# A pre-norm transformer layer on 8 cores: where Wf's casting transfers and one tile's transposes stand in the start phase

## The diff under test

Wf's four transfers are no longer issued ahead of the slots, behind the wait for 18 casts of VectorE. GpSimd now issues two of them in slot 3 and two in slot 4, each behind its softmax scaling of that slot and behind a wait for the reload of V tile 0 (s_vl[0]). The first output chain waits for the two transfers of its half only, and the second for the other two. Tile 4's transposes on TensorE move from slot 2 to slot 3, and their eviction on VectorE from slot 3 to slot 4.

```diff
@@ gpsimd
-                    g.wait_ge(s_castd, 18)
-                    for q in range(4):
-                        weight(q, wf, wf_in, q)
                     for n in range(LAST):
                         if 0 <= n - 1 < NS:
...
                                 ALU.mult).then_inc(s_sc, 1)
+                        if n in (3, 4):
+
+                            g.wait_ge(s_vl[0], 16)
+                            for q in range(2 * (n - 3), 2 * (n - 3) + 2):
+                                weight(q, wf, wf_in, q)
                         m = 4 if n == 1 else tile_at(n, -18)
@@ tensor, out_chain
-                        if k == 0:
-                            for q in range(4):
-                                t.wait_ge(s_w[q], 16)
+                        if m == 0:
+                            t.wait_ge(s_w[2 * half], 16)
+                            t.wait_ge(s_w[2 * half + 1], 16)
@@ tensor, slots
-                        m = tile_at(n, -14)
+                        m = {2: None, 3: 4}.get(n, tile_at(n, -14))
                         if m is not None:
                             transposes(m)
@@ vector, slots
-                        m = tile_at(n, -13)
+                        m = {3: None, 4: 4}.get(n, tile_at(n, -13))
                         if m is not None and m >= 4:
                             evict_t(m)
```

## The computation

```python
def _L0_attn_ref(x, Wq, Wk, Wv, Wfc):
    Q = (x @ Wq.T).reshape(b, s, 16, 64)
    K = (x @ Wk.T).reshape(b, s, 16, 64)
    V = (x @ Wv.T).reshape(b, s, 16, 64)
    scores = jnp.einsum('bshd,bstd->bsht', Q, K) / math.sqrt(64)
    attn = jax.nn.softmax(scores, axis=-1)
    out = jnp.einsum('bsht,bstd->bshd', attn, V).reshape(b, s, 1024)
    return out @ Wfc.T

def _L0_ffn_ref(x, w_gate, w_up, w_down):
    # wg, wu, wd: the int32 weights times 1/127
    gate = jnp.einsum('bsd,hd->bsh', x, wg)
    up = jnp.einsum('bsd,hd->bsh', x, wu)
    return jnp.einsum('bsh,dh->bsd', silu(gate) * up, wd)

x = x + _L0_attn_ref(_layernorm(x), Wq, Wk, Wv, Wfc)
x = x + _L0_ffn_ref(_layernorm(x), w_gate, w_up, w_down)
```

## Where the time went without the edit

| | us |
|---|---|
| median of 3 runs | 1564.23 |
| lowest run | 1563.07 |
| profiled execution: device time | 1564.18 |
| profiled execution: span of the slowest core (7) | 1562.4 |
| spans of cores 0 to 3 | 1560.4, 1558.3, 1560.7, 1558.3 |
| spans of cores 4 to 7 | 1562.0, 1562.2, 1561.3, 1562.4 |
| TensorE busy (97% of the span) | 1522.6 |
| TensorE busy in 56 to 73 us, core 7 (granted clock 0.80) | 10.74 |
| TensorE busy in 73 to 92 us, core 7 (granted clock 0.91) | 10.63 |
| TensorE busy in 73 to 92 us, core 3 (granted clock 1.00) | 14.55 |
| TensorE busy in 92 to 124 us, core 7 | 32.00 |

### Profiler output for the unedited kernel

The page is one execution under the profiler, slowest core; times in us unless marked ns, Lnnn a source line. Parts: engine busy times, 40 slices in busy tenths (PEclk is TensorE's granted clock), DMA queues, the critical chain, the costliest instruction groups (busy, mean ns, idle before and its releaser), DMA issues.

```text
span 1562.4 us, 25969 instructions; the slowest of 8 cores (1558.3 to 1562.4 us)
## 1 busy us (share of the span) xinstructions
PE 1522.6 (97%) x8832; PEld 813.7 (52%) x8832; DVE 616.8 (39%) x1078; ACT 571.8 (37%) x1350; POOL 415.6 (27%) x535
## 2 busy tenths in 40 slices
PE   5689999999999999999999999999999999999999
PEld 2357777777777644444444444444444444444444
DVE  4478887888888763111111112111111111111111
ACT  5478888888888852001101101101101100110110
POOL 2247878788787754000000000000000000000000
PEclk9999999999999999999999999999999999999999
DMA  9968887878789697530022013013004004002001
GB/s 264 217 132 149 159 167 143 177 146 169 152 153 190 140 268 244 129 109 13 1 71 64 1 41 95 0 41 95 1 28 108 0 14 122 1 14 91 5 0 55
DMA packets 203615, 155.01 MB, mean 99 GB/s; under 512 B 171040, under 2 KB 171040, under 8 KB 202336
## 3 DMA queue, kind: packets, MB, share of 16 engines
q1 hardware_dynamic: 197888, 123.75, 31.4%
q0 software_dynamic: 5600, 29.60, 10.8%
HBM read 115.34 MB, written 69.21 MB: 118 GB/s over the span
## 4 chain that ended last, share of the span: by engine, by line
PE 93%; DMA 4%; ACT 1%; issue 1%; DVE 0%; SPq 0%; POOL 0%; DVEq 0%; ACTq 0%; POOLq 0%
PE pQ L606 21%; PE pQ L526 13%; PE pS L632 11%; PE pT L613 10%; PE pV L613 10%; PE pO L555 7%; PE pV L539 7%; PE pP L632 5%; PE pO L632 5%; PE pP L584 2%; PE pS L570 2%; DMA arena<-wk 1%; DMA arena<-wq 1%; DMA d_v<-arena 1%; DMA arena<-wv 1%; PE pT L503 1%
## 5 line engine op out<-in xcount | busy, mean ns | idle before, releaser
L752 ACT ACTIVATE sg<-pQ 128x512 bf16<-128x512 f32 x185 | 110.5, 597 | 812.8 <-PE pQ L606 812.8
L606 PE MATMUL pQ<-arena 128*128 128x512 bf16 x1536 | 362.8, 379 | 0.2 <-issue 0.2
L606 PEld LDWEIGHTS pQ<-arena 128*128 128x128 bf16 x1536 | 149.7, 98 | 179.0 <-issue 0.3
L526 PE MATMUL pQ<-arena 128*128 128x256 bf16 x1792 | 213.9, 273 | 0.0
L613 PE MATMUL pV<-arena 128*128 128x512 bf16 x768 | 181.4, 379 | 0.0
L613 PE MATMUL pT<-arena 128*128 128x512 bf16 x768 | 181.4, 379 | 0.0
L526 PEld LDWEIGHTS pQ<-arena 128*128 128x128 bf16 x1792 | 170.6, 98 | 17.7
L710 ACT ACTIVATE arena<-pQ 64x512 bf16<-64x512 f32 x256 | 151.7, 592 | 48.5 <-PE pQ L526 34.1
L632 PE MATMUL pS<-arena 128*128 128x512 bf16 x768 | 168.4, 379 | 0.0
L472 POOL TENSOR_TENSOR arena<-arena,rc 128x512 bf16<-128x512 bf16 x128 | 133.1, 1040 | 122.1 <-DVE rc L904 102.0
L862 DVE TENSOR_TENSOR arena<-sg,pT 128x512 bf16<-128x512 bf16 x93 | 64.0, 688 | 251.8 <-PE pT L613 251.8
(11 more groups left out here) (61 smaller groups left out, 1168.7 us busy)
## 6 DMA issues: line engine op xcount, KB each, us to landing
arena<-x SPq DMA_DIRECT2D x32, 512.0 KB, 6.6
d_x<-arena SPq DMA_DIRECT2D x32, 512.0 KB, 5.8
arena<-d_x SPq DMA_DIRECT2D x24, 512.0 KB, 8.0
y<-arena SPq DMA_DIRECT2D x24, 512.0 KB, 2.6
d_v<-arena SPq DMA_DIRECT2D x64, 128.0 KB, 5.3
arena<-d_v SPq DMA_DIRECT2D x32, 256.0 KB, 8.7
d_xn<-arena POOLq DMA_DIRECT2D x32, 256.0 KB, 6.9
d_wg<-wg POOLq DMA_DIRECT2D x24, 256.0 KB, 7.7
```

The source lines that it names most:

```text
L526: mm = t.matmul(pQ[u % 2][:, 256 * half:256 * (half + 1)], w[:, at_:at_ + 128], xnT[:, j * 512 + par * 256:j * 512 + par * 256 + 256], sta ...
L606: mm = t.matmul(pG[h % 2][:], wg[h][:, j * 128:(j + 1) * 128], x2T[s % 2][:, j * 512:(j + 1) * 512], start=(j == 0), stop=(j == 7))
L752: a.activation(sg[i % 2][:], pG[i % 2][:], AF.Silu, bias=0.0, scale=DEQ).then_inc(s_sl, 1)
```

## On the chip

Change in run time: +0.57%.

The changed kernel took 1572.61 us (median of 4 runs, 1571.63 to 1573.22) against 1564.23 us before: a ratio of 1.0057 with a 95% interval of 1.0032 to 1.0081. It is slower by about 8 us, inside 2%, and outside the predicted range of 1556.5 to 1564.5 us. The profiled execution took 1572.84 us, and its spans are 1567.1, 1567.1, 1571.0, 1567.5, 1568.9, 1570.5, 1568.5 and 1566.9 us on cores 0 to 7.

The account below looks back on a forecast made before the run. TensorE hardly idles from 92 us, so only the start phase counts: 3.9 plus 1.3 us gained, less 0.3 for transposes and 0 to 2 on some cores, about 4.2 us: 1560.0 us, range 1556.5 to 1564.5.

Parts of the forecast that it names:

- the freed store and the vanished wait in slot 3: Start phase: tile 0's store lands near 65 to 67 us, its reload near 70 to 72 us; values matmul gains 3.9 us.
- moving the transposes costs next to nothing: Slots 2 and 3: tile 4's moved transposes fit mostly into waits for ScalarE's evictions; 0.3 us taken off the gain.
- the deadline of tile 1's store: Slot 7: its values matmul wants the store and reload of V tile 1 near 88 us.
- 0 to 2 us for the store beside Wf: Before slot 7: Wf's transfers run beside tile 1's store and reload, costing some cores 0 to 2 us.
- The scenario named for a slower end: Tile 1's store stretched by 10 us, Wf late; slots 7 to 9 idle 8 us, clock falls: 1568 us.
- the clock's term: Start phase: without the reload wait TensorE's clock stays up, V chain 1.89 us instead of 3.20 us: 1.3 us gained.
- The 5.2 us: Start phase: most that could be gained, 3.9 us of reload wait plus 1.3 us of clock.

## Afterwards

### Why the prediction was wrong

**Main cause.** The change moved Wf's four casting transfers from beside the store of V tile 0 to beside the store of V tile 1, and the second store is wanted more urgently. From its issue to that of its reload it took 18.1 us on average instead of 6.1 us. ScalarE's eviction of V tile 3 in slot 6 reuses the buffer which that store reads, and waited 7.0 to 8.8 us for it on every core. The first Q chain of slot 8 began at 99.1 us on average instead of 91.7 us, and on seven cores the rest took as long as before. With Wf's transfers left out the same store took 4.4 us, the wait was gone, and slot 8 began 10.2 us earlier on average (88.9 us against 99.1 us). With two of the four transfers the store took 11.9 us and the wait 1.2 to 2.2 us.

**Right: the freed store and the vanished wait in slot 3.** It was forecast that the store of tile 0, freed of Wf, would land near 65 to 67 us and the first values matmul would follow its V chain at once. It landed at about 64 us on the slowest core, having taken 3.5 us on average instead of 12.5 us, and the matmul at 74.57 us on the slowest core had no idle time. By the V chain of slot 5 that core was 2.4 us ahead (80.36 us against 82.75 us before).

**Right: moving the transposes costs next to nothing.** Moved alone they gave a ratio of 0.9980 (0.9954 to 1.0005). With only Wf moved, slot 8 began at 99.1 us on average, as with both moved.

**Wrong: the deadline of tile 1's store.** The prediction took the reload for slot 7's values matmul, near 88 us, as the first thing to want that store. The wait in the V eviction comes a slot earlier: `if half == 0 and m >= 2: a.wait_ge(s_vst[m % 2], ...)`, tile 3 waiting for tile 1, reached at about 83 us. The prediction has no term for it. The absence of this wait alone would not have saved the forecast. With two more V buffers ScalarE's wait went away, but the reload wait of 3.9 to 9.4 us took its place and the kernel stayed slower (ratio 1.0041, 1.0016 to 1.0065).

**Wrong: 0 to 2 us for the store beside Wf.** The stretch was read from the kernel before, where the store of tile 0 took 13.72 us on the slowest core, but it was priced as the worst case instead of the likely one. That store was issued 5 us behind the first of Wf's transfers, so it met only what was left of them. The store of tile 1 was issued about 1 us ahead of the first two and 4 us ahead of the last two, and met all four: 17.1 to 19.3 us on the eight cores. The first two transfers added 3.8 us each and the last two 3.1 us each (4.4, 11.9 and 18.1 us with none, two and four). In the sum, 5.2 less 0.3 less this term gives 4.2, so only 0.7 us was booked for it. The scenario named for a slower end, 1568 us, had the stretched store and the slower clock right, but not who waits: it has slots 7 to 9 idle for the reload and for a late Wf, while the wait was ScalarE's in slot 6, and no wait for Wf shows in the trace of the changed kernel. Its stretch was too small (10 us, against 12.0 us more than before and 13.7 us more than without Wf), and it was left outside the range.

The traces show how the large transfers stretch the small one. The store consists of two transfers of 1024 pieces of 128 bytes each. On the changed kernel's slowest core the first 1024 had moved by 76 us, before Wf's packets began to. The others moved beside Wf's, and from 83 to 90 us both queues moved the same number of packets, 307 each, whatever their size. From 87 to 89 us, with the queue, its packets, MB and share of the 16 engines' time (Wf is in the software queue, the store in the hardware queue):

```profile
q0 software_dynamic: 95, 0.32, 98.5%
q1 hardware_dynamic: 96, 0.01, 7.2%
```

The kernel before shows the same on core 7 from 66 to 68 us, beside the store of tile 0:

```profile
q0 software_dynamic: 83, 0.31, 100.5%
q1 hardware_dynamic: 83, 0.01, 6.5%
```

Without Wf the hardware queue moved 1244 packets from 73 to 75 us on core 2. Where the counts are equal, the store's small pieces went at the pace of Wf's large ones, and it landed with or soon after the last of them. The Trainium skill, page "DMA: Bandwidth & Descriptors", section "Queues, rings and completion order", says that each DMA engine takes turns between the queues that have work, a packet at a time. The equal counts agree with such turns, but this is not shown in full: no run here changed the size of the pieces, and the counts are not equal everywhere. On core 2 from 81 to 83 us the store moved 523 packets against Wf's 90; from 83 to 88 us Wf and the store moved 206 and 208 on core 4, but 227 and 119 on core 0 and 191 and 812 on core 1. The store of tile 2 met the same when Wf was issued in slots 5 and 6: it took 21.0 us on average, and on core 6 from 86 to 88 us the queues moved 81 and 78 packets.

**Wrong: the clock's term had the wrong sign.** 1.3 us were booked as gained, since a V chain ran in 3.20 us instead of 1.89 us behind the old wait. The new wait was longer, and two chains behind it ran in 3.57 us each. On the slowest core the account closes: 2.4 us ahead in slot 5, 6.4 us behind at the V chain of slot 6 (92.86 us against 86.46 us), then 1.7 us for that chain, 1.7 us for the output chain and about 0.4 us for the Q chain and the small ones, together 10.2 us (101.84 us against 91.67 us for the Q chain of slot 8). With only two of Wf's transfers the same shows at a smaller size: the waits were 1.2 to 2.2 us, but slot 8 began 4.0 us later than with none.

**Mis-sized: what there was to gain.** The 5.2 us were read off core 7, which had the longest wait for the reload (3.93 us). In the kernel before, cores 0 and 2 waited only about 1 us for it, and cores 1, 3 and 6 not at all (core 6 idled 2.0 us there, behind VectorE). Leaving Wf out altogether moved slot 8 by only 2.8 us on average and 2.6 us on the latest core (93.5 to 90.9 us). That was the whole sum at stake, against a cost of 10.2 us, which leaves slot 8 7.4 us later (91.7 to 99.1 us). Each of these starts is from one execution; moving the transposes alone shifted the mean by 1.5 us (to 90.2 us), so the 2.8 us are known only roughly.

**What stays open.** In some executions single cores lost 2.5 to 5.8 us more near 485 to 515 us, at another V store of 17 to 19 us that nothing of this change touches, and that set the device time of the profiled executions without Wf (1563.84 us, though seven cores had spans under 1560 us) and with Wf alone moved. Which of the transfers around it is to blame was not tried.

### What to carry to other kernels

Moving a bulk transfer off one small transfer puts it beside the next one; list every wait on that next one, buffer reuse as well as data, with the time at which each is reached, before counting a gain. Price the collision by how much of the bulk is still to come when the small transfer is issued: one issued ahead of or with the bulk meets all of it. Read the sum at stake from all cores and not from the slowest alone, and count with each new wait of TensorE the chains that run slowly behind it.

### What the runs showed of the hardware

- A V store of 256 KB took 4.4 us alone and 18.1 us (up to 19.3 us) beside four casting transfers of another queue (11.9 us beside two); in slots 5 and 6 they stretched the store of tile 2 to 21.0 us on average.
- For long stretches two queues with work moved equal numbers of packets whatever their size: 307 (0.04 MB) and 307 (1.13 MB) from 83 to 90 us on core 2 of the changed kernel. There the store in small pieces went at the pace of the large transfers; other cores had stretches with unequal counts.
- Behind a wait of ScalarE of 2.2 us, on top of the idle time that TensorE has in these slots anyway, two following chains of 8 matmuls took 3.57 us instead of 1.89 us on one core (5, with half of Wf); on cores 1 and 7, with waits of 1.2 us, the first took 2.5 us and the second 3.57 us. The granted clock of 73 to 92 us on core 5 was 0.80, against 1.00 on a core of the kernel without Wf.
- After the start phase nothing was absorbed: the rest of the program took 1468.9 to 1469.2 us on all eight cores of the kernel before and 1468.9 to 1469.4 us on seven of the changed one.
